# A four-layer graph kernel: new orders at the end of layer 0, an earlier gather mark, and another group sent home by scatters

### What does this kernel compute?

```python
x = _layernorm(x + _L0_gnn_ref(adj, x, L0_gnn_attn), axis=-1)   # alpha = softmax(leaky_relu(s_i + s_j) masked by adj); alpha @ x
x = _layernorm(x + _L1_gnn_ref(x, adj), axis=-1)                # max over neighbours, 0 where there is none
x = _layernorm(x + _L2_gnn_ref(x, adj), axis=-1)                # the same
x = _layernorm(x + _L3_gnn_ref(x, adj, L3_gnn_W, L3_gnn_a), axis=-1)  # h = x @ W, softmax weights, attention @ h
```

### What was edited?

It has five parts. Eight spill maps that read the same packed slot and add to the same chunk are summed into one map, so one matmul call takes the place of eight in every `sums`. FIRST goes from 4 to 6: in layers 1 and 2 the mark `gathered_p` covers chunks 6, 7 and the packed slots only, and chunks 4 and 5 are merged behind the later mark. In layer 0 the addition of the returned sums to the rows (`nat`) is a step apart from the normalising (`norm`), the three orders of steps behind the last tile change, and the last two batches of each layer have banks that let them go ahead without waiting for the reads of the batch before. In layer 2, ScalarE takes the second root ahead of the copy of h. In layer 3, groups 0, 1, 2 go home by matmuls and group 3 by scatters (before: 0, 1, 3 and 2).

```diff
+JOINED = list(range(1, 9))
-FIRST = 4
+FIRST = 6
+LAST_EARLY = len(BATCHES) - 2
...
-             31: ["rest_decode3", "classes3", "rank3", "index3", "lone_a3", "score2", "pack3", "weigh2", "turn2", "split2", "splitb2", "norm1",
-                  "lone_b3", "turn3", "score3", "weigh3", "norm2", "split3", "splitb3", "lone_d3",
-                  "late_score3", "late_weigh3", "late_split3", "late_splitb3", "norm3"]}
+             31: ["rest_decode3", "classes3", "rank3", "index3", "lone_a3", "score2", "pack3", "lone_b3", "weigh2", "nat1", "turn2",
+                  "split2", "splitb2", "lone_d3", "norm1", "turn3", "score3", "weigh3", "nat2",
+                  "late_score3", "late_weigh3", "split3", "splitb3", "late_split3", "late_splitb3", "norm2", "norm3"]}
...
-            31: ["back_a1", "places3", "permute3", "packs3", "back_b1", "score2", "weigh2", "lone_a3", "back_a2", "back_b2", "score3", "weigh3",
-                 "lone_c3", "late_weigh3", "back_a3", "back_b3", "late_back3"]}
+            31: ["back_a1", "places3", "permute3", "packs3", "score2", "lone_a3", "back_b1", "weigh2", "lone_c3", "back_a2", "score3", "back_b2",
+                 "weigh3", "late_weigh3", "back_a3", "back_b3", "late_back3"]}
...
-             31: ["split1", "score2", "split2", "norm1", "lone_b3", "score3", "norm2", "split3", "late_score3", "late_split3", "norm3"]}
+             31: ["split1", "score2", "lone_b3", "split2", "norm1", "score3", "late_score3", "split3", "late_split3", "norm2", "norm3"]}
...
-TURNED = [0, 1, 3]
-SCATTERED = 2
+TURNED = [0, 1, 2]
+SCATTERED = 3
...
                 pool.wait_ge(normed_act, act_norms(3, SCATTERED))
-                pool.wait_ge(normed_dve, dve_norms(3, SCATTERED))
-                for c in range(GT):
+                for c in [*range(CUT, GT), *range(CUT)]:
+                    if c == 0:
+                        pool.wait_ge(normed_dve, dve_norms(3, SCATTERED))
...
                         if j == 0:
                             normalise(2, g, j, lo, hi)
-                        else:
-                            root(2, g, j, lo, hi)
...
                         last.then_inc(x3t_copied, 1)
+                        if j == 0:
+                            root(2, g, 1, 0, CUT)
...
-                if b and (layer == 0 or hi == GT):
+                if b and hi == GT and b != LAST_EARLY:
                     pe.wait_ge(totals_read, b)
+                elif b > LAST_EARLY:
+                    pe.wait_ge(totals_read, LAST_EARLY)
...
-                        spilled = [i for i in range(NSPILL) if spill_chunk(SPILL[i][0]) == c]
+                        spilled = [i for i in range(NSPILL) if spill_chunk(SPILL[i][0]) == c and i not in JOINED[1:]]
...
                 for g in range(G):
+                    if g == G - 1:
+                        bring_home(2, [0], 0, GT)
                     unpack_dst(3, g)
...
                 sums(2 * G + 1, W3)
-                bring_home(2, range(HALVES), CUT, GT)
-                bring_home(2, range(HALVES), 0, CUT)
+                bring_home(2, [1], 0, GT)
...
+            def add_nat(g, j):
+
+                t0 = g * GT + j * HT
+                dve.wait_ge(returned, norms(0, g, j) + 1)
+                V.tensor_tensor(ranked[:, t0:t0 + HT, 0:F], ps_nat[j][:, :].rearrange("p (t f) -> p t f", t=HT),
+                                record[:, t0:t0 + HT, 0:F], ALU.add).then_inc(nat_read, 1)
...
+                    if g == 2:
+                        turn_rows3(2)
                     add_totals(b)
                     normalise(3, g, 0, CUT, GT)
...
-                    if g == 1:
-                        turn_rows3(G - 1)
```

More of the change, by code:

```diff
@@ L45 @@
 NSPILL = len(SPILL)
+JOINED = list(range(1, 9))
+assert {(b, k > 6) for k, _, b, _ in SPILL[1:9]} == {(1, True)}
 NPACK = 2
@@ L87 @@
 LOW_SPILLS = [i for i, (k, _, _, _) in enumerate(SPILL) if k < DIRECT]
+LOW_SPILLS_LATE = [i for i in LOW_SPILLS if spill_chunk(SPILL[i][0]) < FIRST]
 assert [SPILL[i][0] for i in TOP_RUN] == list(range(DIRECT, SLOTS)) and TOP_RUN == list(range(len(TOP_RUN)))
@@ L111 @@
 TOPS = [b for b in BATCHES if b[3] == GT]
+LAST_EARLY = len(BATCHES) - 2
 STEPS = {0: 15, 1: 7, 2: 7, 3: 16}
-DVE_AFTER = {3: ["half_decode0"], 7: ["rest_decode0", "classes0"], 8: ["rank0"], 9: ["index0", "lone_a0"], 10: ["turn0"], 11: ["lone_b0"], 12: ["pack0"], 14: ["lone_d0"],
+DVE_AFTER = {3: ["half_decode0"], 7: ["rest_decode0", "classes0"], 8: ["rank0"], 9: ["index0", "lone_a0"], 10: ["turn0"], 11: ["lone_b0"], 12: ["pack0"], 13: ["join_rows0"], 14: ["lone_d0"],
              15: ["decode1", "classes1"], 16: ["rank1"], 17: ["index1", "lone_a1"], 18: ["lone_b1", "score0"], 19: ["weigh0"], 20: ["pack1"],
              21: ["split0"], 22: ["splitb0", "lone_d1"],
[1 row of a table removed]
[1 row of a table added]
              27: ["weigh1"], 28: ["pack2", "half_decode3", "split1"], 29: ["splitb1"], 30: ["lone_d2"],
[3 rows of a table removed]
[3 rows of a table added]
 PE_AFTER = {9: ["places0"], 10: ["permute0"], 11: ["lone_a0"], 12: ["packs0"], 13: ["lone_c0"],
@@ L196, in split_in, with split_from @@
             return got[:, 0:GT, 0:F], flat.rearrange("p (i c f) -> p i c f", i=PARTS, c=GT)
+        def split_from(b, first, end):
+            bank, at = (banks[0], first - AT[0]) if BATCHES[b][3] == CUT else (ps_totals[first // 4], first % 4)
+            return bank[:, at * F:(at + end - first) * F].rearrange("p (c f) -> p c f", f=F)
         def gat(layer, g, width):
@@ L215, in gnn_kernel @@
         to_row = sb("to_row", [P, NSPILL, P], F32)
+        joined_rows = sb("joined_rows", [P, P], F32)
         a3_cols = sb("a3_cols", [P, 2], F32)
@@ L326, in ps_wp, with ps_total @@
             return banks[6 if layer else 7][:, 40:40 + 3 * NPACK]
-        def ps_total(c, n=1, late=False):
-            if late:
-                return banks[0][:, c * F:(c + n) * F]
+        def ps_total(b, c, n=1):
+            layer, g, lo, hi = BATCHES[b]
+            if hi == CUT:
+                return banks[4 if layer else 0][:, c * F:(c + n) * F]
             at = AT[c]
-            return ps_totals[at // 4][:, (at % 4) * F:(at % 4 + n) * F]
+            bank = [banks[0], banks[1]] if b == LAST_EARLY else ps_totals
+            return bank[at // 4][:, (at % 4) * F:(at % 4 + n) * F]
         ps_mean = banks[6][:, F:2 * F]
@@ L359, in gnn_kernel @@
         searched = sem("searched")
+        joined_made = sem("joined_made")
         attn_loaded = sem("attn_loaded")
@@ L431, in gnn_kernel @@
         home_copied = sem("home_copied")
-        last_home_copied = sem("last_home_copied")
         out_written = sem("out_written")
@@ L527, in _ @@
                         t0 = g * GT + j * HT
-                        if g == G - 1 and j:
-                            sp.wait_ge(last_home_copied, 1)
-                        else:
-                            sp.wait_ge(home_copied, i * HALVES + j + 1)
+                        sp.wait_ge(home_copied, i * HALVES + j + 1)
                         sp.dma_start(out_rows[:, t0:t0 + HT, :], ranked[:, t0:t0 + HT, 0:F]).then_inc(out_written, 16)
@@ L704, in split @@
                 for first, end in SPANS[lo, hi]:
-                    last = nc.scalar.copy(parts[:, 0, first:end, :],
-                                          ps_totals[first // 4][:, (first % 4) * F:(first % 4 + end - first) * F].rearrange("p (c f) -> p c f", f=F))
+                    last = nc.scalar.copy(parts[:, 0, first:end, :], split_from(b, first, end))
                 last.then_inc(split_high, 1)
@@ L788, in bring_home @@
                     g = TURNED[i]
-                    for j in range(1 if g == G - 1 else HALVES):
+                    for j in range(HALVES):
                         t0 = g * GT + j * HT
@@ L813, in _ @@
                     root(3, g, 1, 0, CUT)
-                    if 0 < g < G - 1:
+                    if g:
                         bring_home(g - 1)
-                bring_home(2)
             with act.Else():
@@ L930, in sums @@
                 layer, g, lo, hi = BATCHES[b]
-                hi_all = hi
                 got = gat(layer, g, width)
-                if b and (layer == 0 or hi == GT):
+                if b and hi == GT and b != LAST_EARLY:
                     pe.wait_ge(totals_read, b)
+                elif b > LAST_EARLY:
+                    pe.wait_ge(totals_read, LAST_EARLY)
                 def add_runs(lo, hi, before):
@@ L943, in add_runs @@
                         opens = (first, end) in (runs(lo, hi)[0], (3, 4)) if lo else whole is None and first == 1
-                        late = layer > 0 and hi_all < GT
                         closes = first == 0 and layer > 0
                         for k in range(depth):
-                            last = mm(ps_total(first, n, late), ident[:, :], rows[:, :, k, :], start=(opens and k == 0), stop=(closes and k == depth - 1))
```

(42 more changed lines are left out.)

### What did one profiled run look like?

The page is one execution under the profiler, slowest core; times in us unless marked ns, Lnnn a source line. Parts: engine busy times, 40 slices in busy tenths (PEclk is TensorE's granted clock), DMA queues, the critical chain, the costliest instruction groups (busy, mean ns, idle before and its releaser), DMA issues.

```text
span 948.1 us, 10617 instructions
## 1 busy us (share of the span) xinstructions
PE 459.5 (48%) x3759; PEld 393.3 (41%) x3772; DVE 493.6 (52%) x1706; ACT 248.5 (26%) x381; POOL 568.3 (60%) x648
## 2 busy tenths in 40 slices
PE   1545759839657836161708013222226014284757
PEld 0213428728657836161708012122226013284756
DVE  5648385796668450849493415344351025467261
ACT  5756665652013310101010102020202024333220
POOL 4204767377374017777777477777772777777740
PEclk9859979979787978576868555555556557596978
DMA  9999999862123012323232212222221222232210
GB/s 360 429 401 418 399 386 387 326 191 52 24 49 55 23 32 54 75 55 76 54 74 54 54 53 70 59 75 53 75 51 42 53 54 53 53 75 55 54 51 25
DMA packets 36473, 117.97 MB, mean 124 GB/s; under 512 B 10425, under 2 KB 22465, under 8 KB 32065
## 3 DMA queue, kind: packets, MB, share of 16 engines
q1 hardware_dynamic: 17664, 79.29, 21.2%
q0 software_dynamic: 18176, 37.76, 17.7%
q10 hardware_dynamic: 576, 0.20, 0.1%
HBM read 106.61 MB, written 10.60 MB: 124 GB/s over the span
## 4 chain that ended last, share of the span: by engine, by line
POOL 30%; PE 27%; DVE 19%; issue 12%; DMA 9%; ACT 3%; ACTq 0%; SPq 0%; DVEq 0%; POOLq 0%
POOL big L643 24%; PE bank L947 7%; DMA work<-in_adj_dram 6%; POOL work L643 6%; PE bank L1081 4%; PE bank L1042 3%; PE bank L980 3%; PE bank L1010 2%; DVE sel_mem L1523 2%; PE bank L957 2%; PE bank L866 2%; DMA big<-table,index 2%; DVE moments L1469 1%; DVE work L1538 1%; PE bank L1031 1%
## 5 line engine op out<-in xcount | busy, mean ns | idle before, releaser
L643 POOL DMA_INDIRECT big<-table,index x305 | 296.9, 973 | 178.1 <-issue 91.5
L643 POOL DMA_INDIRECT work<-table,index x239 | 230.1, 963 | 87.5 <-issue 72.6
L730 ACT ACTIVATE work<-work 128x4096 bf16<-128x4096 uint32 x32 | 115.7, 3615 | 71.1 <-DMA work<-in_adj_dram 41.6
L1042 PE MATMUL bank<-ranked,sel_mem 128*128 128x128 f32 x512 | 65.2, 295 | 86.6 <-DVE sel_mem L1523 86.6
L715 ACT ACTIVATE deviation<-variance 128x6 f32<-128x6 f32 (+2 forms) x32 | 6.6, 205 | 377.0 <-DVE variance L1474 377.0
L1042 PEld LDWEIGHTS bank<-ranked,sel_mem 128*128 128x128 f32 x512 | 64.4, 211 | 87.6 <-DVE sel_mem L1523 87.6
L866 PE MATMUL bank<-work,fold_w 128*128 128x512 bf16 x243 | 73.5, 453 | 1.0 <-issue 0.4
L1533 DVE TENSOR_REDUCE big<-big 128x128 f32<-128x256 f32 (+5 forms) x28 | 31.2, 1116 | 54.4 <-DMA big<-table,index 53.8
L925 PE MATMUL bank<-dst_parts,shifts_bf 128*128 128x3 bf16 x96 | 3.8, 167 | 110.2 <-DVE dst_parts L1169 110.2
L947 PE MATMUL bank<-big,shifts 128*128 128x128 f32 (+1 forms) x290 | 47.1, 327 | 16.2 <-ACT big L803 10.8
L1533 DVE TENSOR_REDUCE work<-work 128x128 f32<-128x256 f32 (+5 forms) x28 | 31.3, 1117 | 41.1 <-DMA work<-table,index 40.5
(11 more groups left out here) (252 smaller groups left out, 1018.6 us busy)
## 6 DMA issues: line engine op xcount, KB each, us to landing
work<-in_adj_dram SPq DMA_DIRECT2D x32, 2048.0 KB, 13.8
big<-table,index POOLq DMA_INDIRECT x305, 2.6
work<-table,index POOLq DMA_INDIRECT x239
table<-record SPq DMA_DIRECT2D x1, 2112.0 KB, 17.4
table<-ranked SPq DMA_DIRECT2D x8, 258.0 KB, 4.6
sel_mem<-in_x_dram SPq DMA_DIRECT2D x1, 2048.0 KB, 9.2
table<-work SPq DMA_DIRECT2D x4, 390.0 KB, 2.7
table<-record SPq DMA_DIRECT2D x4, 384.0 KB, 2.9
```

Of the source, the lines that this page charges most:

```text
L643: pool.indirect_dma_start(out=got[:, slot, :], out_offset=None, in_=table, in_offset=bass.IndirectOffsetOnAxis(ap=ap, axis=0)).then_inc(la ...
L730: nc.scalar.activation(mask_buf[t % 2], adj_buf[t % 3].bitcast(U32), ACT.Copy, accum_out=row_sum[:, t:t + 1]).then_inc(masked, 1)
L1042: last = mm(ps_own(c)[:, 0, :], sel32[:, t, ORDER[c] * P:(ORDER[c] + 1) * P], ranked[:, g * GT + t, 0:F], start=(t == 0), stop=(t == GT - 1))
```

### What were the times without the change?

| what | value |
|---|---|
| median of three runs | 950.44 us (947.89 to 951.87) |
| the profiled execution's own time | 950.15 us |
| its span | 948.1 us |
| busy: GpSimd / VectorE / TensorE / ScalarE | 568.3 / 493.6 / 459.5 / 248.5 us |
| chain that ended last: GpSimd / TensorE / VectorE / issue / DMA | 30 / 27 / 19 / 12 / 9 % |
| gathers, line 643 (into big and work) | 305 + 239, 973 and 963 ns each |

### Did it help?

Run time went down by 1.2%.

The changed kernel takes 938.01 us (936.6 to 940.57) against 950.18 us for the kernel before, a ratio of 0.9876 (95% interval 0.9843 to 0.991). The span of the profiled execution fell from 948.1 to 938.5 us; the changed kernel's profiled execution was the slowest of its four (940.57 us), so its trace shows less of the gain than the medians do.

The account below looks back on a forecast made before the run. The prediction took the kernel as a chain of stages with different limits and costed each touched stage: -14 + 5 - 2 - 1.5 = -12.5 us, so 938 us, range 928 to 948 us.

Parts of the forecast that it names:

- End of layer 0: End of layer 0: turning back should start near 314 us instead of 329.05 us, 14 us saved, all on the path.
- about 1.65 us a batch: End of layer 0: joining away seven of twelve spill matmul calls saves about 1.65 us in each batch.
- Layer 1: Layer 1: with FIRST at 6 a merge of some 2.0 us moves behind the unpack; 5 us lost.
- Layer 2: Layer 2: the second root no longer waits for the copy of h; 2 us saved.
- The new way home: End of layer 3: group 3 goes home by scatters instead of 16.7 us of bringing home; net 1.5 us saved.
- The slip of group 3's scores: Layer 3: half of group 2's way home, 8.4 us, stands before group 3's score matmuls, which slip some 7 us.
- eight scatters at 1.3 us plus their landing: End of layer 3: what the end gains in exchange for losing the 16.7 us of bringing home.
- slower case: Layer 0's gain vanishes, layer 1 loses 6 us, slipped scores cost 4 us at the end: 959 us; slower 0.06.

### Why the total was right and two of its terms were wrong

The time of 938.0 us was forecast and 938.01 us was measured, but as a sum of terms of which two missed, so the closeness was luck. The main cause of the measured 12.2 us is a pair of equal gains, from which two losses are taken. Put alone into the kernel before, the joined spill map brought it from 949.8 to 936.7 us. Put alone, the new orders and banks at the end of layer 0 brought it to 937.0 us. Against those 26 us stand the new way home of layer 3 (with the old one the changed kernel took 927.6 us, so it costs 10.4 us) and the later merge in layers 1 and 2 (with the old mark 934.5 us, so about 3.5 us, which is not clear of the noise in the time itself; layer 1's stage shows 4.5 us).

- **End of layer 0, forecast 14 us, measured 18.9 us up to layer 1's first gather.** The mechanism was right: with the orders alone, turning back starts 13.2 us behind the start of group 3's sums instead of 25.9 us. Counted from group 3's ranking, the changed kernel saved 15.0 us, close to the forecast; a part of it that the forecast did not name is the clock, as the first 26 matmuls of group 3's sums took 3.12 us at a granted clock of 1.00 instead of 5.88 us at 0.50. The other 3.9 us were won before that ranking (239.7 us instead of 243.6 us). The joined map had been put down as "about 1.65 us a batch" inside the 14 us; it saves 1.56 us a batch, but in all four batches of layer 0, two of which run before the ranking.
- **The joined map in layer 3, not in the sum.** The step that failed is the scope of that term. The chain of waits of the kernel before had the spill matmuls, 2.68 us each, on it in three of layer 3's four batches. With the map alone, layer 3 became 5.7 us shorter (215.9 us instead of 221.6 us).
- **Layer 1, forecast 5 us lost, measured 6.3 us.** Putting the mark back took 4.5 us off layer 1, so the merge behind the unpack is the larger part, as forecast. The rest came with the new orders: with these alone layer 1 took 185.7 us instead of 184.0 us, with the joined map alone 183.7 us. How the orders lengthen it is open.
- **Layer 2, forecast 2 us saved, measured 1.7 us.** The reason was in part another. Up to the issue of its last table write the layer became 3.5 us shorter (186.2 us instead of 189.7 us). With the new orders alone and the root as before it was 188.3 us, with the early root and the old mark 186.8 us, so about 1.5 us belong to the root; these two kernels also differ in the joined map and the way home, but neither works in layer 2. The other 2 us came with the new orders (1.4 us) and the later merge (0.6 us). Then that write landed in 3.6 us instead of 1.7 us and took 1.9 us back. So the number came out by effects that were not in the forecast.
- **The new way home, forecast 1.5 us saved, measured 10.4 us lost.** The forecast's own terms do not give a saving: 16.7 us less, eight scatters at 1.3 us and a slip of 7 us more make 0.7 us lost, before any landing. The slip of group 3's scores was foreseen at 7 us; VectorE waited 9.6 us for them, as the 64 matmuls in front took 10.28 us at a granted clock of 0.70 and not 8.4 us (half of 16.66 us, at 0.86). With both halves moved behind the last sums the wait fell to 0.2 us and the kernel to 930.0 us. The term that failed is the other side: "eight scatters at 1.3 us plus their landing" was taken as the whole end. Landing is short: a small memset, put behind GpSimd's wait for the scatters, ran 1.7 us after the last issue. But the program ended 9.6 us behind that memset. From ScalarE's last normalising to the end the scatters took 21.2 us and the matmuls 21.7 us, so nothing paid for the slip. With plain stores in place of the scatters that stretch was 7.6 us. In layer 3 as a whole the loss of 10.4 us and the joined map's 5.7 us make the measured 4.7 us.

The forecast's slower case was summed loosely: 950.4 us with 6 and 4 us on top and layer 2's 2 us off is 958.4 us, not 959 us. Nothing hangs on it.

What happens in the last 9.6 us no row of the profile shows. That it goes with GpSimd's scatters rests on that memset and on the run without scatters; whether GpSimd itself or its DMA queue needs the time is not separated.

### What carries over to other kernels?

A shortened step can be worth its saving once for every time it stands on the chain that ended last, so count its pieces there over the whole kernel before putting it into one stage's sum. A right total does not show that its terms are right: cut both traces at the same events and compare stage by stage. Before moving the last piece of work to another engine, price the way from its last work to the program's end, and keep optional work out of the queue in front of a small step that others wait for.

### What did the runs show of the hardware?

Scatters from GpSimd as the last work are followed by a long silent close. In the changed kernel and two of its variants (with the old gather mark, and with group 2's way home at the end) the span ended 11.0 to 11.4 us behind the end of the last scatter's issue, of which 9.6 us lie behind the memset that shows the scatters landed. In the kernel before and the four other runs, whose last work was a store from SyncE, it ended 3.9 to 4.6 us behind the end of that store's issue, landing included. In the kernel before, group 2's scatters were all issued by 914.73 us of 948.1 us, so there the same close would be hidden.

The same table write landed in one of two times, whatever its distance from the write before it. Layer 2's last write, 130 KB, landed in 1.7 us when issued 4.0 us behind the first in the kernel before, and in 3.6 us at the same distance with the joined map alone. At 2.0 us it landed in 3.6 us in the changed kernel and in 1.9 us in its variant with the old way home. What decides is open, and a stage that ends with such a write can differ by 2 us for this alone.

The same 26 f32 matmuls took 5.88 us at a granted clock of 0.50 (1.2 GHz) after TensorE had idled for 4.15 us, and 3.12 us at 1.00 (2.4 GHz) right behind 7.09 us of matmuls.
